# Decoder layer on eight cores: banded 32-by-32 self score tiles, norms by pointer operands, token mixing on Pool and DVE

**Trace summary.** The page is one execution under the profiler, slowest core; times in us unless marked ns, Lnnn a source line. Parts: engine busy times, 40 slices in busy tenths (PEclk is TensorE's granted clock), DMA queues, the critical chain, the costliest instruction groups (busy, mean ns, idle before and its releaser), DMA issues.

```text
span 128.3 us, 4034 instructions; the slowest of 8 cores (123.5 to 128.3 us)
## 1 busy us (share of the span) xinstructions
PE 109.9 (86%) x1386; PEld 68.5 (53%) x1386; DVE 85.9 (67%) x242; ACT 61.6 (48%) x126; POOL 43.3 (34%) x103
## 2 busy tenths in 40 slices
PE   0306997979999999999999999899987999988990
PEld 0204854455456556655467655644653555767880
DVE  4849679897049999984127555783778483588652
ACT  0171412116452364139696775419633969634330
POOL 6769028790000930500005239620249001221100
PEclk9999999985599999999999999999999999999999
DMA  2793000000000000000000000000000000000022
GB/s 72 157 198 81 4 5 8 0 0 0 5 3 0 5 0 8 0 0 5 0 5 0 5 0 5 0 3 3 5 0 0 5 0 0 5 0 3 0 82 82
DMA packets 5374, 2.41 MB, mean 19 GB/s; under 512 B 1144, under 2 KB 5356, under 8 KB 5356
## 3 DMA queue, kind: packets, MB, share of 16 engines
q1 hardware_dynamic: 3916, 1.84, 5.7%
q10 hardware_dynamic: 1440, 0.33, 1.4%
HBM read 1.65 MB, written 0.53 MB: 17 GB/s over the span
## 4 chain that ended last, share of the span: by engine, by line
PE 65%; DVE 17%; issue 8%; DMA 5%; ACT 1%; SPq 1%; DVEq 1%; POOL 1%; ACTq 0%; POOLq 0%
PE bank L392 13%; PE bank L344 13%; DVE neg_max L1243 8%; PE bank L314 7%; PE bank L198 5%; DMA x<-x 5%; PE bank L275 3%; PE bank L221 3%; PE bank L426 3%; PE bank L353 3%; PE bank L406 2%; PE bank L297 2%; PE bank L233 2%; PE bank L268 2%; PE bank L234 1%
## 5 line engine op out<-in xcount | busy, mean ns | idle before, releaser
L1243 DVE TENSOR_REDUCE neg_max<-bank 128x4 f32<-128x512 f32 (+1 forms) x64 | 32.9, 576 | 11.1 <-PE bank L314 11.0
L909 ACT ACTIVATE probs<-bank,mask_cols 77x512 f32<-77x512 f32 x32 | 19.7, 687 | 6.8 <-PE bank L353 6.8
L904 ACT ACTIVATE probs<-bank 128x512 f32<-128x512 f32 x32 | 16.9, 604 | 11.6 <-PE bank L353 11.4
L392 PE MATMUL bank<-probs,v_heads 128*32 128x128 f32 (+1 forms) x512 | 20.0, 282 | 0.0
L773 POOL TENSOR_TENSOR root<-spreads,neg_half 128x2 f32<-128x2 f32 x12 | 8.7, 722 | 28.0 <-DVE spreads L1196 28.0
L746 POOL TENSOR_SCALAR kq_heads<-kq,head_mask 128x256 f32<-128x256 f32 x24 | 11.0, 478 | 19.0 <-ACT kq L837 19.0
L392 PEld LDWEIGHTS bank<-probs,v_heads 128*32 128x32 f32 (+1 forms) x512 | 12.6, 111 | 8.8 <-issue 8.3
L344 PE MATMUL bank<-kq_heads,kq 32*128 32x512 f32 x64 | 14.6, 717 | 0.0
L275 PE MATMUL bank<-ident_rows,window_rows 32*128 32x128 bf16 x256 | 10.9, 226 | 1.3 <-ACT ck L861 0.6
L275 PEld LDWEIGHTS bank<-ident_rows,window_rows 32*128 32x128 bf16 x256 | 7.1, 97 | 8.4 <-issue 7.7
L756 POOL TENSOR_SCALAR ck_heads<-ck,head_mask 128x154 f32<-128x154 f32 x16 | 6.0, 398 | 15.1 <-ACT ck L861 15.1
(11 more groups left out here) (113 smaller groups left out, 183.7 us busy)
## 6 DMA issues: line engine op xcount, KB each, us to landing
x<-x SPq DMA_DIRECT2D x4, 128.0 KB, 6.3
y<-x SPq DMA_DIRECT2D x4, 128.0 KB, 1.9
ctx<-ctx SPq DMA_DIRECT2D x4, 77.0 KB
w_raw<-L_attn_Wq ACTq DMA_DIRECT2D x1, 64.0 KB, 2.7
w_raw<-L_xattn_Wq ACTq DMA_DIRECT2D x1, 64.0 KB, 3.2
wT<-L_attn_Wk SPq DMA_DIRECT2D x1, 64.0 KB, 3.1
w_raw<-L_xattn_Wk ACTq DMA_DIRECT2D x1, 64.0 KB, 3.7
wT<-L_attn_Wv SPq DMA_DIRECT2D x1, 64.0 KB, 6.1
```

The lines of the kernel that those rows point to most:

```text
L392: last = nc.tensor.matmul(dst[32 * c:32 * c + 32, T * (2 * b + half):T * (2 * b + half) + T], v_heads[s][p % 2][0:KEYS[s], b, I * r + i, : ...
L904: nc.scalar.activation(dst[:, b, r, :], src[:, :], ACT.Exp).then_inc(exp_done, 1)
L909: nc.scalar.activation(dst[0:TC, b, r, :], src[0:TC, :], ACT.Exp, bias=mask_cols[:, c:c + 1])\
L1243: nc.vector.tensor_reduce(neg_max[:, unit_no[s, p], r, b, :], bank_of["max", s, p, b, r][:, 0:I * KEYS[s]].rearrange("p (i k) -> p i k", i=I),
```

**Starting point.**

- median of three runs: 130.11 us
- the profiled execution: its own time, span: 130.38 us, 128.3 us
- spans of the 8 cores: 123.5 to 128.3 us
- mean granted TensorE clock, by core: 0.968 to 1.000
- PE busy, instructions: 109.9 us (86%), 1386
- VectorE busy, instructions: 85.9 us (67%), 242
- ScalarE busy, instructions: 61.6 us (48%), 126
- Pool busy, instructions: 43.3 us (34%), 103
- chain that ended last: PE 65%, VectorE 17%, issue 8%, DMA 5%

**Task.**

```python
# 1: self attention, 16 heads of 8, causal window of 64 keys
x = x + softmax(mask_window(q k^T * 8**-0.5)) v @ Wo
# 2: cross attention to 77 context rows, an additive mask of -100 * mask
x = x + softmax(q k^T * 8**-0.5 - 100 * mask) v @ Wo.T + bo
# 3: feed-forward with token mixing; n = layernorm(x), prev = n shifted by one token
xr = mu_r * n + (1 - mu_r) * prev
xk = mu_k * n + (1 - mu_k) * prev
x = x + sigmoid(xr @ W_r.T) * (relu(xk @ W_k.T) ** 2 @ W_v.T)
```

**Patch.**

- A self score tile is split into four blocks of 32 output rows. A query block is computed against the 96 keys that its window can reach, a key block against the up to 96 queries that can see it; each matmul contracts 32 rows and writes 32 rows. The window mask is one matmul per block. The self maximum reads 384 columns instead of 512.
- The norm's two operations on a pair, with the mean and the root broadcast, become four, of one sequence each with a per-partition scalar operand, and the variance's epsilon is added on Pool.
- The feed-forward's mixed inputs are made explicitly, by five Pool operations (pairs 0 to 2) or three VectorE operations (pair 3); each product is then one matmul instead of two, and the mixed weights are no longer made.
- `keep_warm` puts 28 matmuls of ones into banks before their next use (their results are not read): 16 at the start and 12 in the tail.
- The order of the work is new on every engine, the four self units come before the four cross units, and loads change their queue or order.

```diff
 R, I, J = 4, 4, 2
+BLOCK, BAND = 32, WIN + 32
-        window = [sb(f"window{n}", [P, P], BF16) for n in range(2)]
-        window_rows = [sb(f"window_rows{n}", [P, 4, P], BF16) for n in range(2)]
+        window = [sb("window0", [BLOCK, 4, T], BF16), sb("window1", [BLOCK, 3, BAND], BF16)]
+        window_rows = [sb("window_rows0", [P, 4, T], BF16), sb("window_rows1", [P, 3, BAND], BF16)]
-        wT = sb("wT", [P, 13, P])
-        (SQ, SK, SV, SO, CQ, CK, CV, CO, FR, FK, FV, FR_LAST, FK_LAST) = range(13)
+        wT = sb("wT", [P, 11, P])
...
+            def keep_warm(n, count):
...
+                for _ in range(count):
+                    nc.tensor.matmul(banks[n][:, :], ones[:, 0:P], ones[:, :], start=True, stop=True)
...
-            def add_window(dst, which, r, c):
-                g = slice(32 * r, 32 * r + 32)
-                nc.tensor.matmul(dst[:, :].rearrange("p (i k) -> p i k", i=I)[:, :, 32 * c:32 * c + 32],
-                                 window_rows[which][g, c, :],
-                                 ident_rows[g, :].unsqueeze(1).to_broadcast([32, I, 32]),
-                                 start=(c == 0), stop=False, skip_group_check=True, tile_position=(32 * r, 0))
+            def query_block(a):
+                return slice(BLOCK * a, BLOCK * a + BLOCK), max(0, BAND - BLOCK - BLOCK * a), BAND
+            def key_block(a):
+                return slice(BLOCK * a, BLOCK * a + BLOCK), BLOCK * a, min(T, BLOCK * a + BAND)
             def max_step(s, p, b, r, n, step):
                 if step == 0:
                     dst = take(("max",) + key, n)
                     if s == SELF:
...
+                        for a in range(4):
+                            rows, _, _ = query_block(a)
+                            nc.tensor.matmul(dst[rows, 0:I * BAND].rearrange("p (i k) -> p i k", i=I),
+                                             ident_rows[g, :],
+                                             window_rows[1][g, min(a, 2), :].unsqueeze(1).to_broadcast([32, I, BAND]),
+                                             start=True, stop=False, skip_group_check=True,
+                                             tile_position=(32 * r, BLOCK * a))
...
                 dst = bank_of[("max",) + key]
-                if s == SELF and step < 4:
-                    add_window(dst, 1, r, step)
-                if step == 4:
+                if step == 1:
                     if s == SELF:
...
-                        q, k = kq[p][g, 1, T * b:T * b + T], kq_heads[p][g, :, 0, T * b:T * b + T]
+                        for a in range(4):
+                            rows, lo, hi = query_block(a)
+                            k = T * b + BLOCK * (a - 2)
+                            last = nc.tensor.matmul(dst[rows, 0:I * BAND].rearrange("p (i k) -> p i k", i=I)[:, :, lo:hi],
+                                                    kq[p][g, 1, T * b + BLOCK * a:T * b + BLOCK * a + BLOCK],
+                                                    kq_heads[p][g, :, 0, k + lo:k + hi],
+                                                    start=False, stop=True, skip_group_check=True,
+                                                    tile_position=(32 * r, BLOCK * a))
...
+                    last.then_inc(max_made, 1)
                     max_no[key] = len(max_no) + 1
                     taken[n] = ((max_taken, max_no[key]),)
             def exp_step(s, p, b, r, n, step):
                 key = (s, p, b, r)
                 g = slice(32 * r, 32 * r + 32)
                 if step == 0:
-                    take(("exp",) + key, n)
+                    dst = take(("exp",) + key, n)
                     if s == SELF:
...
+                        for a in range(4):
+                            rows, _, _ = key_block(a)
+                            nc.tensor.matmul(dst[rows, :].rearrange("p (i t) -> p i t", i=I), ident_rows[g, :],
+                                             window_rows[0][g, a, :].unsqueeze(1).to_broadcast([32, I, T]),
+                                             start=True, stop=False, skip_group_check=True,
+                                             tile_position=(32 * r, BLOCK * a))
                 dst = bank_of[("exp",) + key]
-                if s == SELF and step < 4:
-                    add_window(dst, 0, r, step)
-                if step == 4:
+                if step == 1:
                     if s == SELF:
...
-                        k = kq[p][g, 0, T * b:T * b + T]
+                        for a in (3, 2, 1, 0):
+                            rows, lo, hi = key_block(a)
+                            nc.tensor.matmul(dst[rows, :].rearrange("p (i t) -> p i t", i=I)[:, :, lo:hi],
+                                             kq[p][g, 0, T * b + BLOCK * a:T * b + BLOCK * a + BLOCK],
+                                             kq_heads[p][g, :, 1, T * b + lo:T * b + hi],
+                                             start=False, stop=False, skip_group_check=True,
+                                             tile_position=(32 * r, BLOCK * a))
...
-                if step == 5:
+                        nc.tensor.matmul(dst[0:TC, :], ck[p][g, TC * b:TC * b + TC],
+                                         kq_heads[p][g, :, 1, T * b:T * b + T], start=True, stop=False,
+                                         skip_group_check=True, tile_position=(32 * r, 0))
+                if step == 2:
                     u = unit_no[s, p]
...
-                    nc.tensor.matmul(dst[0:KEYS[s], :], pair_sel[g, b, 0:KEYS[s]],
-                                     shift[g, u].rearrange("p i t -> p (i t)"), start=False, stop=True,
-                                     skip_group_check=True, tile_position=(32 * r, 0)).then_inc(exp_made, 1)
+                    if s == SELF:
+                        for a in (3, 2, 1, 0):
+                            rows, lo, hi = key_block(a)
+                            last = nc.tensor.matmul(dst[rows, :].rearrange("p (i t) -> p i t", i=I)[:, :, lo:hi],
+                                                    pair_sel[g, b, 0:BLOCK], shift[g, u, :, lo:hi],
+                                                    start=False, stop=True, skip_group_check=True,
+                                                    tile_position=(32 * r, BLOCK * a))
+                    else:
+                        last = nc.tensor.matmul(dst[0:TC, :], pair_sel[g, b, 0:TC],
+                                                shift[g, u].rearrange("p i t -> p (i t)"), start=False, stop=True,
+                                                skip_group_check=True, tile_position=(32 * r, 0))
+                    last.then_inc(exp_made, 1)
                     exp_no[key] = len(exp_no) + 1
                     taken[n] = ((exp_done, exp_no[key]),)
             def scores(*tiles):
-                for step in range(6):
+                for step in range(3):
...
             def mix_key(p, n):
...
-                dst = take(("fk", p), n)[:, 0:NT].rearrange("p (b t) -> p b t", b=PAIR)
-                nc.tensor.matmul(dst, wT[:, FK, :], xeT[p][:, :, 1:T + 1], start=True, stop=False)
-                nc.tensor.matmul(dst, wT[:, FK_LAST, :], xeT[p][:, :, 0:T], start=False, stop=True)\
...
+                nc.tensor.matmul(take(("fk", p), n)[:, 0:NT], wT[:, FK, :],
+                                 x_key[p % 2][:, :, :].rearrange("p b t -> p (b t)"), start=True, stop=True)\
                     .then_inc(fk_made, 1)
                 taken[n] = ((relu_ready, p + 1),)
             def mix_gate(p, n):
...
                 dst = take(("fr", p), n)
                 for b in range(PAIR):
-                    nc.tensor.matmul(dst[:, D * b:D * b + D], xeT[p][:, b, 1:T + 1], wT[:, FR, :],
-                                     start=True, stop=False)
-                    last = nc.tensor.matmul(dst[:, D * b:D * b + D], xeT[p][:, b, 0:T], wT[:, FR_LAST, :],
-                                            start=False, stop=True)
+                    last = nc.tensor.matmul(dst[:, D * b:D * b + D], x_gate[p % 2][:, b, :], wT[:, FR, :],
+                                            start=True, stop=True)
                 last.then_inc(fr_made, 1)
                 taken[n] = ((tanh_ready, p + 1),)
...
+            keep_warm(0, 2)
+            spread_window(1, 0)
+            keep_warm(1, 4)
+            spread_window(0, 1)
+            keep_warm(2, 9)
             turn_x(0, 0, 2)
-            project_kq(0, 3)
+            keep_warm(3, 1)
+            turn_cross_weights(3)
             turn_x(0, 1, 4)
...
+            turn_sums(1, 2, 4)
+            attend(1, 3, 1, 1, 6)
+            turn_mix_weights(0)
+            turn_x(2, 1, 2)
+            turn_att(1, 2, 7)
+            turn_sums(1, 3, 1)
+            project_o(1, 2, 5)
             mix_key(0, 3)
-            mix_gate(0, 5)
-            turn_att(1, 3, 7)
-            turn_x(2, 1, 1)
+            turn_att(1, 3, 4)
+            mix_gate(0, 6)
             project_o(1, 3, 2)
```

(141 more changed lines are left out.)

710 lines of the change are left out of this document (350 added, 360 removed).

**Predicted.** The prediction took TensorE together with VectorE as the bound. Its sum: 130.1 - 3.5 (self stages) - 2 (start) - 1.5 (clock stretch), tail even, = about 123 us; range 115 to 131.

**After the run.** The edit saved 5.5% of the run time.

The changed kernel takes 123.11 us (median of 4 runs, 122.75 to 123.44), the kernel before 130.16 us beside it (4 runs): a ratio of 0.945, 95% interval 0.942 to 0.949, or 7.05 us less.

What follows compares the result with a forecast made beforehand.

Steps and rivals of the forecast that it cites:

- Even odds that the slow stretch goes, 1.5 us: Stretch at a granted clock of 0.67, losing about 3.3 us: even odds that it disappears, counted as 1.5 us.
- Self stages give 3.5 us: Self-attention stages: VectorE's shorter maxima give back 4 to 5 us, TensorE's groups about 3; counted as 3 to 4 us.
- an estimate of 510 to 550: VectorE's self maximum, reading 384 instead of 512 columns: 510 to 550 ns instead of 681.
- 21 was assumed: TensorE's self maxima: small passes start 21 ns apart, so a group takes 1.0 to 1.4 us, some 0.2 us less.
- Fillers at the start give 2 us: Start: filler matmuls bring first projection passes from 1.19 us per pair to the later 0.67, worth 2 us on the path.
- The tail is even: Tail: halved feed-forward matmuls against Pool's mixing, up to five operations of 0.72 us per pair; no net gain or loss.
- The slower case, 40 ns between small passes and Pool late: 384 added passes 40 ns apart cost 0.5 to 1 us per group, Pool late in tail: near 134 us; slower, chance 0.20.

**Why the prediction was right, and which of its steps were not.**

The forecast of 123 us met the 123.11 us, but its terms did not: some of what it summed was lost again in another stage, and it left out the term that carries most of the time. Errors cancelled, so the match of the number is luck. The stages below, in us, are from one execution of each kernel: up to the first self scores, from there to the last value matmul (probabilities by values), from there to the end. Below the first two rows they are medians of the eight cores.

| kernel | start | middle | tail |
|---|---|---|---|
| before, the core whose clock held | 15.7 | 90.5 | 17.4 |
| before, the slowest core | 17.7 | 93.2 | 17.4 |
| the new order alone | 15.5 | 88.0 | 18.7 |
| the changed kernel | 16.6 | 85.6 | 18.8 |
| the same without fillers | 16.6 | 84.6 | 19.9 |
| the same with the old score tiles | 14.7 | 88.1 | 18.9 |
| the same with the mixing in the weights | 16.4 | 85.3 | 19.9 |
| the same with broadcast norms | 15.0 | 85.6 | 18.8 |

- **Main cause: the new order of the work.** The order alone, with none of the new tiles, fillers, mixing or norms, took 124.36 us against 130.12, 5.8 of the 7.05 us. The reverse, banded tiles, pointer norms and start fillers in the old order, gave no gain (ratio 1.016, 0.994 to 1.039). The prediction had no term for the order.
- **What the order does: nearly half is that TensorE's clock stays up.** In the kernel before, the granted clock fell from 1.00 (2.4 GHz) to 0.50 (1.2 GHz) between 26.2 and 34.7 us, on seven of the eight cores. The stretch of work around the fall took 10.8 us on the core whose clock held, 12.2 where it fell for 3.4 us, and 13.4 to 13.7 on the six cores where it fell for 6.8; behind it all cores took equally long. So the fall cost 2.6 to 2.9 us. In the new order the clock held at a mean of 0.99 or above in 31 of 32 core spans of the changed kernel and in all 32 of the order alone. The order also brought the middle from 90.5 to 88.0 us where the clock had held anyway, and the first self scores, spread over 14.7 to 17.7 us, to 15.3 to 15.7 on all cores; its tail is over 1 us longer. A run that should have changed the clock alone, with fillers ahead of the fall, delayed the work by 1.8 us in the same stretch.
- **"Even odds that the slow stretch goes, 1.5 us": it went, for 2.6 to 2.9 us where the prediction read 3.3, and not by the fillers.** The changed kernel without any filler has no fall in mid-kernel; the old kernel with fillers at its start still has it. Why the clock falls on one core and not on another is not shown: on the core that kept it, TensorE met the same wait of 0.63 us for ScalarE, 1.8 us earlier, and was busy only 1.22 of 2 us there; on the slowest core 1.40 of 2 us. The Trainium skill, page "TensorE: Matmul & The Clock Gate", section "What's actually happening", says that the slow state is the default and that activity releases it. The start agrees with that (fillers brought the first projections from 1.10 to 0.67 us), but these two cores cannot be told apart by it. Which step of the new order holds the clock was not isolated.
- **"Self stages give 3.5 us": 2.5 in the middle, of which 1.9 was lost at the start.** With the old tiles put back the middle took 88.1 us instead of 85.6, but the first self scores began at 14.7 instead of 16.6 us; the whole kernel took 123.57 us, 0.46 more. VectorE's maximum came out as forecast, 547 ns for an estimate of 510 to 550, and TensorE's waits for it in the self stages went from 1.7 to 0.6 us. But much of VectorE's gain became idle time (busy 10.29 of 18 us instead of 16.90), and TensorE's group of four maxima did not shrink: 1.24 to 1.43 us instead of 1.14 to 1.25, with passes 30 ns apart on average where 21 was assumed. That 21 was read from a group that still met the slow start; the next one on the same core had 14. The prediction had no term for the start: with banded tiles Pool makes larger masks first, and the first root of the norms ends about 1.6 us later. In the old order the tiles brought the middle nothing: 90.7 us where the clock held, instead of 90.5.
- **"Fillers at the start give 2 us": nothing there.** They did bring the first projections from about 1.1 to 0.67 us, but the first self scores began at 16.6 us with them and without: the start waited for VectorE's kq_heads. The fillers in the tail gave 1.1 us: without them the granted clock there was 0.50 for 3.4 to 6.8 us, and a pair of passes took 1.19 instead of 0.59. As the middle was 1.0 us shorter without fillers, for a reason not isolated, the whole kernel without them took 0.57 us more.
- **"The tail is even": undone alone, the mixing was worth 1.45 us,** 1.1 of it in the tail, with 124.56 us for the mixing put back into the weights. Pool's five operations took 3.0 us for a pair, not the 3.6 allowed. But the order alone, with the old mixing and no fillers, has as short a tail as the changed kernel, 18.7 against 18.8 us: against that, mixing and fillers together gain nothing there.
- **The slower case, 40 ns between small passes and Pool late, did not come:** the small passes start 30 to 33 ns apart on average, and the one wait of TensorE that Pool's mixing ended in the tail without fillers was 1.34 us.
- **The pointer norms, without a term in the sum, seem to cost rather than pay.** On VectorE they took 8.1 + 6.7 = 14.8 us against 10.2 for the broadcast form in the kernel before and 10.6 in the new order. With the broadcast form the first self scores began at 14.8 to 15.7 us, instead of 16.6, and the changed kernel took 122.67 us; by the times alone (ratio 0.954, 0.936 to 0.971) the two are not parted. The pointer form cost this only beside the banded tiles: with the old tiles and the pointer form the first self scores began at 14.7.

Undone one at a time, fillers, tiles, mixing and norms come to 0.57 + 0.46 + 1.45 - 0.44 = 2.04 us; undone together they cost 1.25. They share waits and do not add up.

**What to carry to other kernels.**

Look at every core's clock and span before the slowest core's path is priced: if cores of one program differ, time the same stretch of work on each, for a late start and a fallen clock look alike in the spans. Here that showed 2.6 to 2.9 us which another order could avoid, so a term for the order belongs in the sum. A part that is worth little when it is undone may have won in one stage and lost in another: compare the stages too. A shorter instruction on an engine that doesn't bound the stage returns much of its time as idle time; a filler pays only where the slowed matmuls are themselves what the next step waits for. When several parts change with the order, run the order alone first.

**What the runs showed of the hardware.**

- **The clock at the start.** The early projections took 1.10 to 1.19 instead of 0.67 us while the profile's clock row read 1.00: a slow start shows in the durations of equal matmuls, not in that row. The profile's records of the clock begin only at 17.6 us on the slowest core of the kernel before and at 14.5 us on the core that kept its clock, where the passes turn fast.
- **The clock in mid-kernel.** In one execution of one program it fell on seven cores and held on the eighth; on the two cores compared, TensorE met the same wait of 0.63 us ahead of it. At half speed 16 value matmuls took 1.08 instead of 0.64 us.
- **Small tiles start in bunches.** In one group matmuls on a sixteenth of the array started 29 to 30 ns apart on average; the old mask matmuls, on 32 rows and the array's full width, 21 ns at the slow start and 14 ns later (16 from 15.45 to 15.68 us). Single starts came closer: a median of 3 ns between small mask matmuls, 11 between small score passes. The Trainium skill, page "TensorE: Matmul & The Clock Gate", section "Wait — 56ns, not 53.3ns?", gives some 25 ns as the least distance of two starts. Here, with four row groups issued together, starts came closer, and the measurement decides.
- **VectorE beside Pool.** The pointer form of the norm's subtraction ran in 284 ns in the median and up to 1169 ns where Pool was at work; the broadcast subtraction, on twice the columns, took at most 447 ns in the same order. Then Pool paid: one mixing add that started 0.04 us behind a broadcast subtraction took 0.92 instead of 0.68 us. The Trainium skill, page "SBUF — State Buffer", section "SBUF: two separate sides", tells of a port pair that one of the two engines holds for a whole instruction; both numbers agree with that.
